# Twelve sine units in another order, and idle matmuls in TensorE's waits, in the prologue of a fused token tower

## The chip, the core and the metric

One core of a Trainium2 chip (trn2). The metric is the time of one execution on the device in microseconds (us). Three runs of the kernel before took 499.59, 500.31 and 502.34 us, a median of 500.31. The profile is of one execution of its own, which took 500.58 us; from its first to its last instruction (the span) it has 498.8 us.

## The reference

4 x 1024 token numbers go through three stages. Everything is float32.

```python
bits = (ids[..., None] & 2 ** arange(16) > 0); coords = 2 * bits - 1        # 16 per token
x = sin(30 * (coords @ w1.T + b1))      # 64 wide
x = sin(30 * (x @ w2.T + b2))
x = sin(30 * (x @ w3.T + b3))
h = (x @ wo.T + bo) * impulse * (ids != 0)                                  # 256 wide
# gated recurrence block on y = layernorm(h), with its own residuals
n = rmsnorm(y);  g, v, d = n @ Wg.T + bg, n @ Wv.T + bv, n @ Wd.T + bd
s[t] = a[t] * s[t-1] + sigmoid(g[t]) * tanh(v[t]);  a = 0.001 + 0.998 * sigmoid(d)
y = y + s;  n = rmsnorm(y);  y = y + (silu(n @ W_gate.T) * (n @ W_up.T)) @ W_out.T
h = h + y
# quantised feed-forward block: h + ffn(layernorm(h)), rounded to 1/256, GELU by 33 break points
```

## The kernel before

The 4096 tokens are eight chunks of 512, and each chunk goes through three stages, each one iteration behind the one before: iteration i makes the embedding, the recurrence and the normalisation of chunk i, the gate/up products (`gate_up`) and the out product (`swiglu_out`) of chunk i-1, and the feed-forward of chunk i-1 and i-2. Iterations 0 and 1 stand written out (`first == 0`, `first == 1`) and hold all one-time work: loading and splitting weights, and the sines. The others run in a loop of two, and a tail ends the last chunk. Each engine has its own instruction list, worked through strictly in its written order; between engines there are only semaphore waits. There is no planner: what is written first is done first.

**The sines.** Two chunks share one pass (their 64 channels lie side by side), so there are four pairs j and three layers, twelve units `(layer, j)`. A unit is `sine_product` on TensorE (a 512-column float32 matmul, two matmul records in the trace, L477), `turns_of` on ScalarE (bias and scale out of PSUM, L823), `reduce` on VectorE (subtract the whole turns, L1059 and L1061) and `sine` on ScalarE (L832). `UNITS` is the order in which all engines take them, and unit n+3 reuses unit n's buffer. A unit of layer 1 or 2 needs the sine of the layer below. The third unit of pair 0, `(2, 0)`, writes the input of the first embedding as well (L831, semaphore `x3_rdy`). Layer 0 needs bits, which VectorE takes out of the token numbers (L1045, L1049), four times 512 tokens.

Before the change the first six units stand in iteration 0, ahead of the first embedding, and the other six in iteration 1, one behind each of the six `gate_up` blocks (L589).

**Idle matmuls.** `keep_warm` (L460) issues matmuls whose result nobody reads: 128 columns of the identity, or 512 columns of a finished sine, also two records each. `WARM` says how many stand at each of seven places.

**The way of chunk 0, iteration 0:** `embed` (L482, four matmuls of 256 columns in two passes), its copy out (L862), statistics (L1155, L1160), two powers and small scalings on GpSimd (POOL, L388 to L402), `spread_scales` (L509), the scaled sines (L1178) split in a high and a low part (L897, L898, L1183, L1184), six folded products for gate, value and decay (L514, L515), six tanh (L909), the decay factor on POOL (L379) and the scan on VectorE (L1190) for each of two halves, transposes back (L637), a sum (L1273), squares (L924), a power on POOL (L428), a scaling (L1288), transposes (L520), high and low parts (L793, L1114). With those the gate/up products of iteration 1 start. Beside this way POOL computes the normalised `x` in four instructions (L410), and ScalarE and VectorE split the gate/up weights into high and low parts (L771, L1092), one half before the tanh and one half after.

**The way of iteration 1:** six `gate_up` blocks of twelve 512-column matmuls (L527), six `swiglu_out` of eight records (L543), folded products of chunk 1, sum and statistics of chunk 0's result (L1231 and on), a power on POOL (L420), its normalisation (L1196), transposes (L520), high and low parts, the transposes of the scan (L637), eight blocks of the feed-forward's first product (L527 with `wf`), with ScalarE's squares (L924) and roundings (L932) beside them; then iteration 2's gate/up products. ScalarE changes its table of functions once in there, for Gelu (L807).

Of the kernel before, what the change touches and what calls it, by code (L numbers as in the profile page):

```python
# [20 lines left out]
F32 = mybir.dt.float32  # L21
# [6 lines left out]
P = 128  # L28
CH = 512
# [25 lines left out]
def tower(nc, ids, ids_rows, w_sine, w_emb, impulse, vectors, w_gvd, w_gu, w_out, f_w1, f_w2, f_b2,  # L55
# [12 lines left out]
    with ExitStack() as ctx:  # L68
# [36 lines left out]
        st_w1 = arena[:, 14848:16896]  # L105
        assert used == 18944 and 5 * 1024 + 2048 + 3072 == 10240

        bits_i = arena[0:2 * BITS, 0:2048].bitcast(I32)
        bits_f = arena[0:2 * BITS, 0:2048].rearrange("p (j n) -> p j n", n=CH)
        turns = place["h3"][:, 0:3 * CH].rearrange("p (j n) -> p j n", n=CH)  # L110
        whole = place["h3"][:, 3 * CH:4 * CH]
# [10 lines left out]
        sw8 = sw[:].rearrange("p a n -> p (a n)").rearrange("p (s n) -> p s n", n=CH // 2)  # L122
        ffn = sb("ffn", [P, FF, CH], F32R)
        st_w2 = sb("st_w2", [P, FF * D])[:]
# [173 lines left out]
        def unit_bank(n):  # L298
            return mmb[n % 4] if n < EARLY else trb[1]

# [154 lines left out]
        def _(pe):  # L455
            def keep_warm(dst, n, moving=None):

                moving = ident[:] if moving is None else moving
                for _ in range(n):
                    pe.matmul(dst[:, 0:moving.shape[1]], ident[:], moving, start=True, stop=True)  # L460
# [3 lines left out]
            keep_warm(trb[1], WARM[0])  # L464
            pe.wait_ge(loads["tok"], NTOKLOAD)

            def sine_product(n):
# [7 lines left out]
                if n >= 4:  # L475
                    pe.wait_ge(s_tok_t, n - 3 if n < EARLY else n)
# [17 lines left out]
            def fold_weights(half):  # L494
# [3 lines left out]
                pe.wait_ge(s_tok_t, half + 3)  # L498
# [943 lines left out]
```

## Time and profile before

| | |
|---|---|
| median of three runs | 500.31 us (499.59 to 502.34) |
| profiled execution | 500.58 us, span 498.8 us |
| TensorE matmuls | busy 94% of the span, 2456 records |
| VectorE, ScalarE, POOL | busy 77%, 62%, 26% |
| mean granted TensorE clock | 0.979 of full speed |
| first embedding, first gate/up product, iteration 2's first gate/up product | start at 24.38, 51.92 and 111.48 us |

A row of the timeline has start and length in us, engine, line, operation, output and inputs, shapes, and the number of instructions in it; in brackets how long the engine had been idle and what ended that. Rows next to each other on one engine are merged, so that a long row may be several instructions. The granted clock is a share of 2.4 GHz: 0.50 is 1.2 GHz.

### The profile page before, as it was taken

How to read it: one execution, taken by the hardware profiler on the slowest of the kernel's cores; microseconds unless marked ns; L12 is line 12 of the kernel's file. 1: busy time of each engine (PE TensorE's matmuls, PEld its weight loads, DVE VectorE, ACT ScalarE, POOL GpSimd, SP SyncE). 2: the span in 40 equal slices, each digit the busy share in tenths (PEclk: the TensorE clock that was granted, in tenths of full speed). 3: DMA queues.
4: the chain of work that ended last, by engine and by line, in shares of the span. 5: the costliest groups of instructions: out<-in, count | busy, mean ns of one | idle time of the engine just before them, and what ended most of it. 6: DMA issues, size and time to landing. Idle time of an engine off the chain costs nothing. (4 is left out here: it accounts for less than half of the span.)

```text
span 498.8 us, 7298 instructions
## 1 busy us (share of the span) xinstructions
PE 471.2 (94%) x2456; PEld 397.3 (80%) x2456; DVE 386.5 (77%) x640; ACT 311.0 (62%) x492; POOL 130.3 (26%) x155
## 2 busy tenths in 40 slices
PE   7867999799999999999999999999999999899994
PEld 5544778578898889888898889888988888699993
DVE  5366567858988797879886989779887978768596
ACT  2375454499348954597439934894479644943880
POOL 1062150231522072206021332205220612000042
PEclk9887999899999999999999999999999999989999
DMA  7600000000001000100001000100010001000002
GB/s 231 245 1 1 1 1 0 0 2 1 1 1 43 1 1 1 43 0 0 0 6 37 0 0 0 42 0 0 0 42 0 0 0 42 0 1 2 1 0 84
DMA packets 7860, 10.35 MB, mean 21 GB/s; under 512 B 735, under 2 KB 6946, under 8 KB 7842
## 3 DMA queue, kind: packets, MB, share of 16 engines
q1 hardware_dynamic: 7842, 10.12, 6.1%
q8 instruction: 10, 0.16, 0.1%
q14 instruction: 8, 0.07, 0.0%
HBM read 5.93 MB, written 4.19 MB: 20 GB/s over the span
## 5 line engine op out<-in xcount | busy, mean ns | idle before, releaser
L543 PE MATMUL bank<-wout,sw 128*128 128x256 f32 x336 | 74.8, 379 | 0.0
L543 PEld LDWEIGHTS bank<-wout,sw 128*128 128x128 f32 x336 | 63.2, 190 | 8.9 <-issue 0.5
L527 PE MATMUL bank<-xt_a_hi,wgu_hi 128*128 128x512 f32 x168 | 69.6, 414 | 0.4 <-ACT arena L932 0.4
L527 PE MATMUL bank<-xt_a_lo,wgu_hi 128*128 128x512 f32 x168 | 65.5, 390 | 0.0
L527 PE MATMUL bank<-xt_a_hi,wgu_lo 128*128 128x512 f32 x168 | 65.5, 390 | 0.0
L1122 DVE TENSOR_TENSOR arena<-arena 128x1024 f32<-128x1024 f32 x29 | 36.5, 1259 | 22.3 <-ACT arena L808 22.3
L554 PE MATMUL bank<-wf_hi,ffn 128*128 128x256 f32 x192 | 46.2, 282 | 0.0
L554 PE MATMUL bank<-wf_lo,ffn 128*128 128x256 f32 x192 | 45.6, 279 | 0.0
L527 PE MATMUL bank<-xt_b_hi,wf_hi 128*128 128x512 f32 x112 | 44.9, 401 | 0.0
L527 PE MATMUL bank<-xt_b_lo,wf_hi 128*128 128x512 f32 x112 | 44.2, 395 | 0.0
L527 PE MATMUL bank<-xt_b_hi,wf_lo 128*128 128x512 f32 x112 | 44.2, 395 | 0.0
L872 ACT ACTIVATE arena<-bank 128x512 f32<-128x512 f32 x42 | 25.4, 604 | 26.7 <-PE bank L527 26.7
L932 ACT ACTIVATE arena<-bank,vecs 128x512 int16<-128x512 f32 x56 | 37.2, 680 | 6.3 <-PE bank L527 6.0
L1132 DVE SCALAR_TENSOR_TENSOR arena<-arena 128x1024 int32<-128x1024 f32 x32 | 39.5, 1234 | 0.6
L814 ACT ACTIVATE ffn<-arena 128x1024 fp32r<-128x1024 int32 x28 | 29.8, 1064 | 14.4 <-DVE arena L1132 14.4
L527 PEld LDWEIGHTS bank<-xt_a_hi,wgu_hi 128*128 128x128 f32 x168 | 31.6, 188 | 8.3 <-issue 1.0
L527 PEld LDWEIGHTS bank<-xt_a_hi,wgu_lo 128*128 128x128 f32 x168 | 31.6, 188 | 7.3 <-issue 1.0
L1125 DVE SCALAR_TENSOR_TENSOR arena<-arena 128x1024 f32<-128x1024 f32 x29 | 36.1, 1246 | 1.0
L527 PEld LDWEIGHTS bank<-xt_a_lo,wgu_hi 128*128 128x128 f32 x168 | 31.5, 188 | 6.7
L554 PEld LDWEIGHTS bank<-wf_hi,ffn 128*128 128x128 f32 x192 | 36.0, 188 | 0.4
L554 PEld LDWEIGHTS bank<-wf_lo,ffn 128*128 128x128 f32 x192 | 36.0, 188 | 0.1
L1211 DVE TENSOR_TENSOR sw<-arena,bank 128x512 f32<-128x512 f32 x42 | 28.9, 689 | 5.7 <-PE bank L527 1.9
(167 smaller groups left out, 1097.2 us busy)
## 6 DMA issues: line engine op xcount, KB each, us to landing
out<-arena SPq DMA_DIRECT2D x7, 512.0 KB, 2.9
arena<-w_gu SPq DMA_DIRECT2D x1, 1536.0 KB, 8.4
arena<-f_w SPq DMA_DIRECT2D x1, 1024.0 KB, 12.2
st_w<-f_w SPq DMA_DIRECT2D x1, 1024.0 KB, 14.1
arena<-w_gvd SPq DMA_DIRECT2D x1, 768.0 KB, 4.8
arena<-w_out SPq DMA_DIRECT2D x1, 768.0 KB, 10.1
out<-arena SPq DMA_DIRECT2D x2, 256.0 KB, 2.1
arena<-ids SPq DMA_DIRECT2D x2, 128.0 KB, 3.4
```

The lines of the kernel that those rows point to most:

```text
L527: mm = pe.matmul(dst, lhs, rhs, start=n == 0, stop=n == len(terms) - 1)
L543: mm = pe.matmul(dst, sw[:, a, rows_], wout[0][:, f, :], start=f == 0 and t % 2 == 0, stop=f == FS - 1 and t % 2 == 1, skip_group_check=True)
L554: mm = pe.matmul(mmb[use % 4][:, t % 2 * D:(t % 2 + 1) * D], ffn[:, b, t * P:(t + 1) * P], wf2[e][:, b, :], start=b == 0 and e == 0, stop= ...
L814: nc.scalar.activation(ffn[:, 2 * q:2 * q + 2].rearrange("p b n -> p (b n)"), grid[:, q % RG, 0].bitcast(I32), ACT.Copy, scale=1.0 / QUANT ...
L872: nc.scalar.activation(th[:, f % 2], mmb[(GU0 + 2 * f) % 4][:], ACT.Tanh, scale=0.5).then_inc(th_rdy[0], 1)
L932: nc.scalar.activation(num[:, b], src, ACT.Identity, bias=f1_b[:, b:b + 1]).then_inc(num_rdy[0], 1)
L1122: V.tensor_tensor(g[:, 1], g[:, 1], g[:, 0], ALU.subtract).then_inc(diff_rdy[0], 1)
L1125: V.scalar_tensor_tensor(out=g[:, 1], in0=g[:, 1], scalar=QUANT / SEG, in1=num2[:, q], op0=ALU.mult, op1=ALU.mult).then_inc(prod_rdy[0], 1)
L1132: V.scalar_tensor_tensor(out=g[:, 0].bitcast(I32), in0=g[:, 0], scalar=QUANT, in1=g[:, 1], op0=ALU.mult, op1=ALU.add).then_inc(interp_rdy[ ...
L1211: V.tensor_tensor(sw[:, f % RA], th[:, f % 2], up, ALU.mult).then_inc(sw_rdy[0], 1)
```

## The change

- `UNITS` is reordered: unit 3 is now `(0, 2)` and unit 4 `(2, 0)`; so the unit that frees the embedding is the fifth (`FIRST = 4`).
- Seven units instead of six stand in iteration 0 ahead of the scaled sines (units 5 and 6 behind the second half of `fold_weights`), three more in iteration 0 after the folded products (7 and 8 before the scan's transposes, 9 behind them), and the last two in iteration 1 behind chunk 1's folded products. None is left between the `gate_up` blocks.
- `WARM` becomes ten pairs: so many idle matmuls of 512 columns (the identity read four times) and so many of 128, all into one bank nobody reads. The eight of 128 ahead of unit 2 become two, the eight behind the folding transposes four; new ones stand behind each fold, behind `spread_scales`, between the new units and ahead of iteration 0's last transposes; the four of 512 behind the scan's transposes become three and one of 128, and in iteration 1 two and two of 512 become one.
- VectorE takes the fourth pair's bits after `reduce(4)`; `reduce(5)` moves from ahead of the folded weights' low parts to behind the scaled sines' low parts; `reduce(6)` to `reduce(9)` follow in iteration 0.
- The splitting of the out weights and of the second feed-forward weights moves into the `gate_up` stretch of iteration 1, where the six units were.
- The staging tiles change: the bits lie in `sw`, the turns in the second half of `grid`, two weight loads land in `num` and `h3`. No DMA is issued earlier or later.

```diff
-WARM = (7, 2, 2, 2, 4, 8, 6)
-UNITS = (0, 0), (0, 1), (1, 0), (2, 0), (0, 2), (0, 3), (1, 1), (1, 2), (1, 3), (2, 1), (2, 2), (2, 3)
-EARLY = 6
+WARM = (2, 1), (0, 2), (0, 4), (1, 2), (1, 0), (2, 2), (1, 2), (3, 1), (0, 3), (1, 0)
+UNITS = (0, 0), (0, 1), (1, 0), (0, 2), (2, 0), (0, 3), (1, 1), (1, 2), (1, 3), (2, 1), (2, 2), (2, 3)
+FIRST, EARLY, MID = 4, 7, 10
...
         def unit_bank(n):
-            return mmb[n % 4] if n < EARLY else trb[1]
+            return mmb[(0, 1, 0, 1, 0, 1, 0, 2, 3, 0, 2, 3)[n]]
...
+            def keep_warm(n):
+                for _ in range(WARM[n][0]):
+                    pe.matmul(trb[1][:], ident[:], ident[:].rearrange("p (o n) -> p o n", o=1).broadcast_to([P, NT, P]),
+                              start=True, stop=True)
+                for _ in range(WARM[n][1]):
+                    pe.matmul(trb[1][:, 0:P], ident[:], ident[:], start=True, stop=True)
...
                         sine_product(0)
                         sine_product(1)
-                        keep_warm(trb[1], WARM[5])
+                        keep_warm(1)
                         sine_product(2)
+                        sine_product(3)
                         pe.wait_ge(loads["small"], NSMALL)
                         pe.wait_ge(s_const, 9)
                         fold_transpose()
-                        keep_warm(trb[1], WARM[6])
-                        for n in range(3, EARLY):
-                            sine_product(n)
+                        keep_warm(2)
+                        sine_product(4)
                         fold_weights(0)
+                        keep_warm(3)
...
                     embed(i, first)
                     if first == 0:
                         fold_weights(1)
+                        sine_product(5)
+                        sine_product(6)
+                        keep_warm(4)
...
+                        pe.wait_ge(s_tok_t, MID)
                     for f in range(FS):
                         gate_up(i, first, f)
-                        if first == 1:
-                            sine_product(EARLY + f)
...
                 if first == 0:
-                    pe.wait_ge(s_tok_y, 4)
-                    keep_warm(trb[1], WARM[1], sines3[:, 0])
                     spread_scales(i)
+                    keep_warm(5)
...
+                if first == 0:
+                    wait(pe, gvd_th, i, 3)
+                    sine_product(EARLY)
+                    keep_warm(6)
+                    wait(pe, gvd_th, i, 4)
+                    sine_product(EARLY + 1)
...
                 if first == 1:
-                    wait(pe, h3_rdy, i - 1, 2)
-                    keep_warm(rowb[1], WARM[2], sines3[:, 0])
+                    for n in range(MID, len(UNITS)):
+                        wait(pe, gvd_th, i, n - MID + 3)
+                        sine_product(n)
+                    wait(pe, xs_rdy, i, 1)
+                    keep_warm(9)
                 if active(first, 1):
                     wait(pe, xn3_rdy, i - 1, 1)
                     to_columns(xn, t4_mm)
-                if first == 1:
-                    keep_warm(rowb[1], WARM[3], sines3[:, 0])
...
                 if first == 0:
-                    keep_warm(trb[1], WARM[4], sines3[:, 0])
+                    keep_warm(7)
+                    wait(pe, gvd_th, i, 5)
+                    sine_product(EARLY + 2)
+                    keep_warm(8)
...
             turns_of(0)
+            sine(0)
             turns_of(1)
-            sine(0)
             turns_of(2)
             sine(1)
+            turns_of(3)
             sine(2)
-            turns_of(3)
             turns_of(4)
             sine(3)
-            turns_of(5)
+            sine(4)
...
                     take_embedding()
-                    sine(4)
-                    folded_hi()
-                    sine(5)
+                    folded_hi(0)
+                    turns_of(5)
+                    folded_hi(1)
+                    turns_of(6)
...
                 if first == 0:
+                    sine(5)
+                    turns_of(7)
                     scaled_hi(0, "gu", st_gu, wgu, 1, norm_w[:, 1, 1:2])
-                    scaled_hi(1, "out", st_out, wout, None, 0.5)
-                    act.wait_ge(s_tok_y, EARLY)
-                    take_sines(i + 1, 1 - parity, pair_)
+                    turns_of(8)
                 if first == 1:
-                    scaled_hi(3, "w2", st_w2, wf2, None, 1.0)
+                    for n in range(MID, len(UNITS)):
+                        turns_of(n)
...
                     ins.then_inc(sq_rdy[0], 1)
+                if first == 0:
+                    sine(6)
+                    act.wait_ge(s_tok_y, FIRST + 1)
+                    take_sines(i + 1, 1 - parity, pair_)
+                    turns_of(9)
...
+                    if first == 1:
+                        if b < 2:
+                            sine(MID + b)
...
                         first_stats()
+                        scale_biases()
+                        folded_lo(0)
+                        scaled_sines()
+                        folded_lo(1)
+                        scaled_sines_lo()
                         reduce(5)
-                        scale_biases()
-                        folded_lo()
-                        scaled_sines()
-                        scaled_sines_lo()
                         split_lo(1, st_gu, wgu, 0)
...
                 if first == 0:
                     split_lo(1, st_gu, wgu, 1)
+                    reduce(6)
                 if first == 1:
-                    for half in range(2):
-                        half_lo(5, st_w2, wf2, 1.0, half)
+                    for n in range(MID, len(UNITS)):
+                        reduce(n)
```

## Rows read from the trace of the kernel before

**Rows 1.** The page: the granted clock in 40 slices of the span, in tenths.
```profile
PEclk9887999899999999999999999999999999989999
```

**Rows 2.** The windows table: stretch, length, busy time per engine, granted clock, DMA share.
```profile
6.10:13.60 7.50, 7.47 (x21) 4.92 (x22) 5.66 (x12) 1.89 (x3) 0.00 (x0) 1.00 0.97 358
17.00:20.40 3.40, 3.40 (x15) 3.17 (x16) 0.61 (x2) 0.15 (x1) 0.00 (x0) 0.50 1.08 352
52.00:84.30 32.30, 32.30 (x136) 25.08 (x136) 20.74 (x37) 15.89 (x26) 6.72 (x10) 1.00 0.00 1
```

**Rows 3.** The timeline from 7 to 24 us, rows of the first sine units.
```profile
7.96 1.91 PE L477 MATMUL bank<-arena,sine_weights 32*128 32x512 f32 x2
...
9.57 0.69 DVE L1061 SCALAR_TENSOR_TENSOR arena<-arena 128x512 f32<-128x512 f32 x1
9.80 3.78 PE L460 MATMUL bank<-ident 128*128 128x128 f32 x16
...
10.50 0.62 ACT L832 ACTIVATE sines<-arena 128x512 f32<-128x512 f32 x1
...
13.38 1.13 PE L477 MATMUL bank<-sines,sine_weights 128*128 128x512 f32 x2
...
16.52 0.63 ACT L832 ACTIVATE sines<-arena 128x512 f32<-128x512 f32 x1 [0.77 <-DVE arena L1061]
...
17.28 2.76 PE L460 MATMUL bank<-ident 128*128 128x128 f32 x12
...
19.84 1.31 PE L477 MATMUL bank<-sines,sine_weights 128*128 128x512 f32 x2
...
23.23 0.63 ACT L831 ACTIVATE arena<-arena 64x512 f32<-64x512 f32 x1 [0.24 <-DVE arena L1061]
```

**Rows 4.** The timeline from 28 to 35 us: a power on POOL, the first folded product.
```profile
28.63 1.42 POOL L391 TENSOR_TENSOR scales<-pin,expo 128x4 f32<-128x4 f32 x1
...
34.05 0.75 PE L514 MATMUL bank<-xs_main,wc_main 128*128 128x512 f32 x1 [2.96 <-DVE xs_rest L1184]
```

**Rows 5.** The timeline from 34 to 52 us, the way to the first gate/up product.
```profile
34.50 1.82 DVE L1092 SCALAR_TENSOR_TENSOR wgu_lo<-arena,vecs,wgu_hi 128x1536 fp32r<-128x1536 f32 x1 [0.60 <-ACT wgu_hi L771]
...
39.75 1.02 POOL L379 TENSOR_SCALAR arena<-arena 128x512 f32<-128x512 f32 x1 [1.30 <-ACT arena L909]
40.80 1.22 DVE L1190 TENSOR_TENSOR_SCAN arena<-arena 128x512 f32<-128x512 f32 x1 [0.52 <-POOL arena L379]
...
42.08 1.97 PE L637 MATMUL bank<-ident,arena 128*128 128x128 f32 x8 [3.47 <-DVE arena L1190]
...
46.96 1.01 POOL L428 TENSOR_TENSOR r<-pin,expo 128x4 f32<-128x4 f32 x1
...
49.21 1.09 PE L520 MATMUL bank<-ident,arena 128*128 128x128 f32 x8
...
51.92 0.47 PE L527 MATMUL bank<-xt_a_hi,wgu_hi 128*128 128x512 f32 x1
```

**Rows 6.** One line's instructions: durations in ns min/median/max, first and last start in us.
```profile
L410 POOL TENSOR_SCALAR arena<-arena,nmean,scales x32: 551/558/2062, 32.1 to 397.0; 128x256 f32<-128x256 f32 x32
```

**Rows 7.** The timeline of TensorE: a unit between gate/up blocks, folded products of chunks 1, 2.
```profile
54.76 1.02 PE L477 MATMUL bank<-sines,sine_weights 128*128 128x512 f32 x2
...
55.85 0.40 PE L527 MATMUL bank<-xt_a_hi,wgu_lo 128*128 128x512 f32 x1
...
84.36 0.58 PE L514 MATMUL bank<-xs_main,wc_main 128*128 128x512 f32 x1
...
138.55 0.59 PE L514 MATMUL bank<-xs_main,wc_main 128*128 128x512 f32 x1
```

**Rows 8.** The timeline from 96 to 112 us: iteration 1's end, iteration 2's first product.
```profile
96.91 1.29 DVE L1273 SCALAR_TENSOR_TENSOR arena<-bank,arena 128x512 f32<-128x512 f32 x2 [1.14 <-PE bank L637]
...
109.07 1.08 ACT L793 ACTIVATE xt_a_hi<-bank 128x512 fp32r<-128x512 f32 x2
...
111.48 0.49 PE L527 MATMUL bank<-xt_a_hi,wgu_hi 128*128 128x512 f32 x1 [0.38 <-ACT arena L932]
```

More of the change, by code:

```diff
@@ L104, in tower @@
         st_gu = arena[:, 11776:14848]
-        st_w1 = arena[:, 14848:16896]
+        st_w1 = place["num"]
         assert used == 18944 and 5 * 1024 + 2048 + 3072 == 10240
[L108 to L111, printed above, removed]
+        turns = place["grid"][:, 4 * CH:7 * CH].rearrange("p (j n) -> p j n", n=CH)
+        whole = place["grid"][:, 7 * CH:8 * CH]
         wt = sb("sine_weights", [P, 3 * P])
@@ L455, in _ @@
         def _(pe):
[L456 to L460, printed above, removed]
+            def keep_warm(n):
[4 more added lines that the diff above has]
+                    pe.matmul(trb[1][:, 0:P], ident[:], ident[:], start=True, stop=True)
             pe.wait_ge(s_const, 4)
-            keep_warm(trb[1], WARM[0])
+            keep_warm(0)
             pe.wait_ge(loads["tok"], NTOKLOAD)
@@ L874, in body @@
                         if first == 1:
[L875 to L878 removed]
+                            if f == 1:
+                                scaled_hi(1, "out", st_out, wout, None, 0.5)
+                            if f < 2:
+                                sine(EARLY + 1 + f)
                             if f == 3:
                                 scaled_hi(2, "w1", st_w1, wf1, None, QUANT)
+                            if f == 4:
+                                scaled_hi(3, "w2", st_w2, wf2, None, 1.0)
                         if f == 0 and active(first, 0):
                             take_embedding()
[L883 removed]
+                        if f == 2 and active(first, 0):
+                            if first == 1:
+                                act.wait_ge(s_tok_y, MID)
                             take_sines(i + 1, 1 - parity, pair_ if parity == 0 else (pair_ + 1) % NPAIR)
@@ L936, in body @@
                         hi_parts(i, t3_mm, xta, t3_hi)
+                        if first == 0:
+                            sine(7)
                     if active(first, 1) and b % 2 and b < 4:
@@ L939, in body @@
                 if active(first, 1):
+                    if first == 1:
+                        act.wait_ge(s_tok_y, len(UNITS))
                     grid_values(i - 1, 1)
@@ L1042, in _, with take_bits @@
             dve.wait_ge(s_mask, 2)
-            for j in range(NPAIR):
+            def take_bits(j):
                 cols = slice(j * CH, (j + 1) * CH)
@@ L1081, in _ @@
             reduce(4)
+            take_bits(3)
             def scale_biases():
@@ L1213, in body @@
                             first_stats()
-                        if first == 1:
-                            reduce(EARLY + f)
-                            if f in (3, 4):
-                                half_lo(4, st_w1, wf1, QUANT, f - 3)
+                        if first == 1 and f in (3, 4):
+                            half_lo(4, st_w1, wf1, QUANT, f - 3)
+                        if first == 1 and f == FS - 1:
+                            half_lo(5, st_w2, wf2, 1.0, 0)
+                            half_lo(5, st_w2, wf2, 1.0, 1)
                         if active(first, 2):
@@ L1276, in body @@
                     split_lo(1, st_gu, wgu, 1)
+                    reduce(6)
                 if first == 1:
-                    for half in range(2):
-                        half_lo(5, st_w2, wf2, 1.0, half)
+                    for n in range(MID, len(UNITS)):
+                        reduce(n)
                 if active(first, 2):
@@ L1289, in body @@
                     ins.then_inc(xn2_rdy[0], 1)
+                if first == 0:
+                    reduce(7)
                 if active(first, 1):
@@ L1293, in body @@
                     lo_parts(i, t3_hi, xta, t3_lo)
+                if first == 0:
+                    reduce(8)
+                    reduce(9)
                 if active(first, 1):
```

55 lines of the change are left out of this document (26 added, 29 removed).

## The prediction

> **What bounds the kernel now.** I read the page first: TensorE is busy 94% of the span, far ahead of the others, and four of the first eight clock slices are below 9, and one of the other 32 [rows 1]. Then the windows table, in stretches cut where the clock changes: from 52 to 84.3 TensorE is busy 32.30 of 32.30 us at full clock, so any matmul taken out there is time won; from 17.0 to 20.4 the granted clock is 0.50, the 1.2 GHz level [rows 2]. Last the timeline of the prologue, asking of each piece of work what it had waited for. Loop and tail run the same instructions before and after, so the question is only how much earlier iteration 2's first gate/up product starts, now at 111.48 [rows 8].
>
> A warning on the clock: the windows table says 1.00 from 6.1 to 13.6, but the 16 records of idle matmuls at 9.80 take 3.78 us, 0.236 each, as the 12 at 17.28 do (2.76 us, 0.230) where the table says 0.50 [rows 2, 3]. The opening runs at half clock too; durations decide. It was down again behind waits of about 3 us: 2.96 us before the first folded product, 3.47 us before the scan's transposes, whose eight records take 1.97 us where the like eight at 49.21 take 1.09 [rows 4, 5].
>
> **Part 1, units 0 to 4: the first embedding comes earlier.** It waits for the sine of (2,0), done at 23.23 + 0.63 = 23.86. Unit (1,0) took 16.52 + 0.63 - 13.38 = 3.77 us from product to sine, unit (2,0) 23.86 - 19.84 = 4.02. Between them TensorE worked off idle matmuls at half clock: (2,0) could have begun at 17.15 and began at 19.84; (1,0) began at 13.38, straight behind the sixteen records [rows 3]. These idle matmuls are the chain now.
>
> After: two idle matmuls end near 10.7; the first sine, now done at 10.50 + 0.62 = 11.12 because its reduction (to 9.57 + 0.69) stands behind the fourth pair's bits and its ScalarE list has another copy first, follows the reduction at once and is done near 10.85, and (1,0) starts at 11.05, 2.3 us earlier. It now probably runs wholly at half clock: 1.91 us as the product at 7.96, instead of 1.13 [rows 3]. Its sine also stands behind the copy of the new unit 3 on ScalarE, about 0.35 us. So it ends at 11.05 + 3.77 + 0.78 + 0.35 = 15.95. Unit (2,0) starts at about 16.15, or at 16.75 if the folding transposes and four idle matmuls (eight records of 0.21) run at half clock; I take 16.4. Then 3.6 to 4.0 us: its sine at 20.1, gain 3.8. Both ends: 19.5 if the clock comes up near 13.6 as before (gain 4.4), 21.3 if (2,0) too is at half clock (2.5). The first fold and the next fillers (1.56 and 1.3 us) fit behind that product while its sine is made.
>
> **Part 2, embedding to folded products.** `reduce(5)` leaves the place beside POOL's first power. That power took 1.42 us there and 1.01 us at 46.96, where VectorE ran nothing against it [rows 4, 5]: 0.4 us. TensorE's new queue (fold 1.5, units 5 and 6 0.86 each, one idle matmul 0.86) is done 0.15 us late for `spread_scales`, so I count 0.25. The two long and two short idle matmuls behind it (2.15 us) end before the folded products can start, 2.96 us behind it. At half clock all of these double and would stand in the way: a rival below.
>
> **Part 3, folded products to first gate/up product (34.05 to 51.92): nothing won.** At full clock the folded products end sooner, and the scan's transposes take 1.09 instead of 1.97 us [rows 5]. Against it stand three things.
>
> First, `reduce(5)` now runs straight ahead of the 1.82 us weight split, and VectorE leaves POOL no pause while POOL makes `x`. One of its four instructions took 2.062 us against a median of 0.558 [rows 6]; it lay beside that split, and the decay at 39.75, which overlaps a two-input VectorE instruction, took 1.02 us [rows 5]. I let one POOL instruction slip in between two VectorE instructions; then the second scan ends at 41.6, 0.4 us sooner than now (40.80 + 1.22).
>
> The GPSIMD Engine Reference of the Trainium skill (section 1, Specifications) says that POOL shares its SBUF interfaces with VectorE and contends with VectorE instructions that have two SBUF inputs. The slow rows agree that this happens; they do not say what wins between two such instructions in a row. By the rule taken strictly, POOL waiting out the whole row, the sum would be 0.9 us smaller.
>
> Without slipping in, worked out from rows: `x` ends behind the split and the multiply that follows it, the first decay behind that, the second behind the first scan of 1.22, and the second scan ends at 42.5, 0.5 us later than now.
>
> Second, product 9 waits for sine 6, which waits for `reduce(6)`, which stands on VectorE behind the second weight split. Counting from the transposes' end: two sums (1.15), split 1.82, reduction 1.15 (0.43 and the 0.69 of line 1061), sine 0.63, product 1.03; then three short idle matmuls, 0.64, ahead of the last transposes. They start 0.7 us after their input is there, taking back most of what the full clock gave. Third, the embedding of chunk 1 (1.8 us) still follows them and ends as late as the low parts.
>
> My count with the scan at 41.6: transposes 42.5, sums 43.65, split 45.35, reduction 46.5, sine 47.15, product 48.25, idle 48.9, transposes 49.95, embedding 51.75, against 51.92 now. But TensorE still idles about 1.6 us ahead of the transposes and as long ahead of product 9; a clock that drops there costs 0.65 to 1.5 us. I count a loss of 0.1, bounds +0.7 and -1.6.
>
> **Part 4, the gate/up stretch: 5.2 us.** From the unit's product at 54.76 to the second gate/up matmul at 55.85 are 1.09 us; one regular step is 0.23, so a unit costs 0.86 and six cost 5.2 us. Cross-check: this stretch took 84.36 - 51.92 = 32.44 us, the same work one iteration on 138.55 - 111.48 = 27.07, a difference of 5.4 [rows 5, 7, 8]. What comes in instead is on other engines: two weight splits on ScalarE (1.5 and 1.9) and one on VectorE (2 x 1.2), where copies, sines and reductions of six units (6 x 1.3 and 6 x 1.15) go. ScalarE is busy 15.89 of 32.3 us there [rows 2]. The out weights must be split when the third block of 12 x 0.23 ends, 8.3 us after the first product; behind the second block's tanh (4.4 us after it) come 0.6 and 1.5, so they are ready after 6.5. VectorE's 2.4 us of splits stand ahead of the scaled sines, which are then ready 1.4 us before TensorE asks. If these covers failed: up to 1.5 us. No moved step carries a DMA, and SP's and POOL's lists stay as they are.
>
> **Part 5, rest of iteration 1: about zero.** Without two 512-column idle matmuls at half clock the scan's transposes no longer run late: VectorE's sum, now held 1.14 us by them, follows at once [rows 8]. But two sines (0.63 each) enter ScalarE's list between the roundings, and there ScalarE is the chain: it runs without a break from the squares to the high parts at 109.07, and iteration 2's first product waits for those [rows 8]. +1.1 - 1.25 = -0.1. Both stand ahead of Gelu, so no table change is added. TensorE, 1 us ahead there, hides the two products.
>
> **Sum.** 3.8 + 0.25 - 0.1 + 5.2 - 0.1 = 9.0 us. Against the profiled execution's 500.58 that is 491.6; that execution lies 0.27 above the median, so I predict 491.3.
>
> **Rivals.**
> 1. *The handoff of chunk 0 loses* (clock drops in a wait of part 3, POOL held out strictly): for it, two waits of 1.6 us remain and VectorE's row has no pause; against it, the waits are half as long as those that now end at half clock. Price 1.0 to 2.4 us: 493.0.
> 2. *The clock stays low through unit (2,0)*: the sixteen unbroken records behind which the clock came up at 13.4 are gone, and a wait and a 32-row product stand in their place. Gain of part 1 2.5, and 0.6 more lost to fold and fillers at half clock: 493.2 to 494.5.
> 3. *The clock comes up earlier*, since the opening idle matmuls now are longer (3.85 us against 3.36 at half clock): 0.8 for the first product and 0.8 for (1,0): 489.7.
> 4. *The gate/up stretch does not shorten*, ScalarE or VectorE becoming its bound: 496.5. Against it, ScalarE's 50% share.
> 5. *Slower*: idle matmuls at half clock stand in front of the work. Deciding point: the clock is 0.50 when the first fold starts, near 17, and stays there until the folded products. Then fillers, fold, embedding and units queue for 11 us instead of 6 ahead of `spread_scales`, and the idle ones behind it take 4.3: the folded products start at about 40.6, 6.6 us later than now. 500.6 + 6.6 - 5.2 + 0.1 = 502.1. Against it, the clock now comes up at 20.4 behind unbroken work from 16.9 on, and this queue is unbroken too.
> 6. *It doesn't do what it says*: the units leave the stretch but the waits are not filled at the right time. That is 1 and 2 together: 495.5.
>
> **Chances.** Forecast 0.52 (own range 489.5 to 492.6); rival 1 0.17; rival 2 0.10; rival 3 0.10; rival 4 0.03; rival 5 0.03; rival 6 0.05. The range to 0.8: 488.9 to 494.8. What this kernel's measurement can tell from no change is about 0.5%, 2.5 us: faster means under 497.8. That holds for all but rival 5 and part of rival 4; parts 1 and 4 are each past it alone. Faster 0.92, same 0.05, slower 0.03.
>
> **What would show it.** Part 1: the 64-row sine of (2,0) ends between 19.5 and 21.3. Part 2: POOL's first power takes about 1.0 us. Part 3: from first folded to first gate/up product about 18 us, transposes and products there at 1.00. Part 4: no sine products between gate/up blocks, the stretch to chunk 1's folded products 27.1 us. Part 5: 27 us from there to iteration 2's first product, which lies near 102.5. I am wrong if loop or tail change length, if a granted clock of 0.50 lasts beyond 20 us, or if TensorE waits inside the gate/up stretch.

## The result: 494.94 us, 6 us gained where 9 were forecast

The changed kernel takes 494.94 us (median of four, 493.50 to 495.93); in the same session the kernel before took 501.16. The ratio is 0.9876, 95% interval 0.9834 to 0.9917. The forecast was 491.3, range 488.9 to 494.8: the direction was right, the size too large by half, and the time lies 0.1 us above the range. Profile to profile it is 500.58 against 494.51, a gain of 6.1; the spans are 498.8 and 492.6.

The page after, granted clock in 40 slices, answers to [rows 1]:
```profile
PEclk9999999799999999999999999999999999989999
```
The prologue's low slices are gone but one; the 8 near the end stands in both kernels. The first slices deceive, as before: the trace's first record of the clock comes at 18.08. The windows table after (stretch, length, busy time by engine, clock, DMA), for [rows 2]:
```profile
8.00:18.00 10.00, 10.00 (x23) 4.85 (x22) 6.25 (x16) 4.30 (x7) 0.00 (x0) 1.00 1.03 392
50.24:77.31 27.07, 27.07 (x124) 22.93 (x125) 18.49 (x31) 12.74 (x18) 5.92 (x10) 1.00 0.00 1
86.35:93.18 6.83, 5.91 (x18) 5.05 (x19) 5.72 (x10) 3.30 (x11) 1.24 (x2) 0.50 0.00 0
```
The first of these says 1.00, but the eight records of idle matmuls at 15.33 below take 0.24 us each, the half-clock length of [rows 3]. The second is the gate/up stretch, now without a gap. The third is new: 6.8 us at 0.50 in iteration 1.

The timeline after, first sine units ([rows 3]), first power on POOL and first folded product ([rows 4]):
```profile
10.85 2.07 PE L479 MATMUL bank<-sines,sine_weights 128*128 128x512 f32 x2
12.85 2.07 PE L479 MATMUL bank<-sw,sine_weights 32*128 32x512 f32 x2
...
15.33 1.91 PE L462 MATMUL bank<-ident 128*128 128x128 f32 x8
17.04 1.54 PE L479 MATMUL bank<-sines,sine_weights 128*128 128x512 f32 x2
...
20.66 0.63 ACT L842 ACTIVATE arena<-arena 64x512 f32<-64x512 f32 x1 [0.77 <-DVE arena L1092]
...
25.69 1.04 POOL L391 TENSOR_TENSOR scales<-pin,expo 128x4 f32<-128x4 f32 x1
...
31.25 0.47 PE L515 MATMUL bank<-xs_main,wc_main 128*128 128x512 f32 x1 [1.05 <-DVE xs_rest L1216]
```
The sine of (2,0) ends at 21.29 instead of 23.86, with everything up to 18 us at half clock. The way to the first gate/up product ([rows 5]):
```profile
39.02 1.09 PE L645 MATMUL bank<-ident,arena 128*128 128x128 f32 x8 [1.64 <-DVE arena L1222]
...
45.92 2.48 POOL L431 TENSOR_TENSOR arena<-arena 128x1024 f32<-128x1024 f32 x1 [1.25 <-DVE arena L1323]
...
46.21 2.73 DVE L1092 SCALAR_TENSOR_TENSOR arena<-arena 128x512 f32<-128x512 f32 x1
46.84 1.08 ACT L804 ACTIVATE xt_a_hi<-bank 128x512 fp32r<-128x512 f32 x2 [0.36 <-PE bank L521]
47.08 1.89 PE L484 MATMUL bank<-wemb,arena 65*128 65x256 f32 x8
...
48.87 1.28 DVE L1146 TENSOR_TENSOR xt_a_lo<-bank,xt_a_hi 128x512 fp32r<-128x512 f32 x2
...
50.24 0.47 PE L528 MATMUL bank<-xt_a_hi,wgu_hi 128*128 128x512 f32 x1 [1.27 <-issue]
```
Line 1092 is the second instruction of `reduce(7)`. It takes 0.69 us where POOL is still and 2.73 us here, beside POOL's sum x2 + h. The low parts stand behind it on VectorE, and TensorE idles 1.27 us until they are there. Iteration 1 ([rows 7, 8]):
```profile
77.31 0.59 PE L515 MATMUL bank<-xs_main,wc_main 128*128 128x512 f32 x1
...
84.90 1.09 PE L521 MATMUL bank<-ident,arena 128*128 128x128 f32 x8 [1.88 <-DVE arena L1228]
87.27 1.97 PE L645 MATMUL bank<-ident,arena 128*128 128x128 f32 x8 [1.28 <-DVE arena L1222]
...
93.91 0.69 ACT L954 ACTIVATE arena<-bank,vecs 128x512 int16<-128x512 f32 x1 [0.87 <-PE bank L528]
...
105.36 0.49 PE L528 MATMUL bank<-xt_a_hi,wgu_hi 128*128 128x512 f32 x1 [0.50 <-ACT arena L954]
```
TensorE idles 1.88 us, then 1.28 us; the clock falls at 86.35, and the products for ScalarE's line 954 come at half clock, so that ScalarE waits 0.87 us for one of them.

Cut at the same instructions, the profiled executions give this ledger in us. Each stage is the difference of two times in the timeline; "rest" goes from iteration 2's first gate/up product to the end of the span. The rows under "after" are the experiments.

| kernel | median | (2,0)'s sine ends | to folded products | to gate/up | to chunk 1's folded | to iteration 2's gate/up | rest |
|---|---|---|---|---|---|---|---|
| before | 501.2 | 23.9 | 10.2 | 17.9 | 32.4 | 27.1 | 387.3 |
| after | 494.9 | 21.3 | 10.0 | 19.0 | 27.1 | 28.1 | 387.3 |
| `reduce(7)` later | 492.9 | 20.9 | 10.5 | 17.6 | 27.1 | 28.0 | 387.5 |
| POOL's sum later | 492.0 | 20.8 | 10.0 | 17.6 | 27.0 | 26.8 | 387.5 |
| iteration 1 filled | 494.0 | 20.6 | 10.0 | 19.0 | 27.0 | 26.8 | 389.1 |
| no idle before (2,0) | 493.7 | 20.2 | 10.0 | 19.0 | 27.1 | 27.1 | 386.5 |
| 128 rows | 490.5 | 17.9 | 9.4 | 19.6 | 28.7 | 26.8 | 386.4 |
| filled further | 494.1 | 20.8 | 10.0 | 19.0 | 27.1 | 26.8 | 386.3 |
| no idle after the opening | 495.2 | 20.0 | 9.4 | 20.5 | 28.3 | 27.7 | 386.9 |
| `reduce(7)` + fill | 491.5 | 20.1 | 10.0 | 17.6 | 27.1 | 26.9 | 386.4 |
| all three | 488.7 | 17.7 | 9.4 | 18.3 | 27.1 | 26.8 | 388.0 |
| all three, fewer idle | 489.4 | 18.2 | 11.0 | 18.3 | 27.1 | 26.8 | 387.1 |
| before, 128 rows | 496.7 | 20.7 | 9.8 | 17.4 | 32.4 | 27.1 | 387.5 |
| zeroed, 32 rows | 494.4 | 21.1 | 10.0 | 19.4 | 27.1 | 27.6 | 387.3 |

Executions of one kernel differ by up to 4.2 us, so kernels one microsecond apart are told apart by their stages. The ratios below are to the kernel before, timed in the same session, with the 95% interval in brackets.

### The profile page after: what moved, and what is told of

It is laid out like the page before. It is cut to its first block and busy times, and to the rows that moved or that the text cites. A ratio compares the mean times of both kernels' runs of the same rounds, so it can differ in the third digit from the quotient of the medians.

```text
span 492.6 us, 7287 instructions
## 1 busy us (share of the span) xinstructions
PE 469.4 (95%) x2450; PEld 393.5 (80%) x2450; DVE 390.8 (79%) x640; ACT 310.3 (63%) x492; POOL 126.3 (26%) x155
## 5 line engine op out<-in xcount | busy, mean ns | idle before, releaser
L528 PE MATMUL bank<-xt_a_hi,wgu_hi 128*128 128x512 f32 x168 | 67.9, 404 | 1.8 <-issue 1.3
L1238 DVE SCALAR_TENSOR_TENSOR arena<-arena,bank 128x512 f32<-128x512 f32 x42 | 28.5, 679 | 6.7 <-ACT arena L883 5.9
```

Source lines behind the costliest of these rows:

```text
L528: mm = pe.matmul(dst, lhs, rhs, start=n == 0, stop=n == len(terms) - 1)
L1238: V.scalar_tensor_tensor(out=th[:, f % 2], in0=th[:, f % 2], scalar=1.0, in1=gate, op0=ALU.add, op1=ALU.mult).then_inc(sg_rdy[0], 1)
```

## The experiments

**What held the gate/up products.** On VectorE, in iteration 0:
```diff
+                if active(first, 1):
+                    interpolate(i - 1, 0)
+                if active(first, 0):
+                    lo_parts(i, t3_hi, xta, t3_lo)
                 if first == 0:
                     reduce(7)
-                if active(first, 1):
-                    interpolate(i - 1, 0)
-                if active(first, 0):
-                    lo_parts(i, t3_hi, xta, t3_lo)
-                if first == 0:
                     reduce(8)
```


> Only `reduce(7)` moves, on VectorE, from ahead of chunk 0's low parts to behind them. Theory (POOL's two-input sum x2 + h holds the second instruction of `reduce(7)` for 2.73 us instead of 0.69, and the low parts stand behind it): the low parts start right behind the high parts, near 47.2 instead of 48.87, the first gate/up product then waits for the embedding alone and starts 17.7 us behind the first folded product instead of 18.99; 493.6 us, 1.3 under the changed kernel. Rival (the low parts are not the gate: another wait, of the embedding or of the copy of unit 9, ends as late): 18.9 and 494.9 us. Second rival (`reduce(7)` then holds the first tanh on ScalarE by way of sine 7, and the gate/up stretch gives it back): 17.7 for this stage, but 27.1 + 1.0 us for the gate/up stretch and 494.7.

The same question by the other engine, POOL's list changed and VectorE's as it was:
```diff
                     wait(pool, xn2_rdy, i, 1)
+                    if first == 0:
+                        wait(pool, t3_lo, i, KD)
                     nc.gpsimd.tensor_tensor(place["x2"], place["x2"], place["h"], ALU.add).then_inc(hx_rdy[0], 1)
```


> VectorE's list is that of the changed kernel; in the first iteration only, POOL's sum x2 + h waits until both low parts are there. Theory (that sum holds VectorE): with nothing on POOL beside it the second instruction of `reduce(7)` takes 0.69 us in its old place, the low parts start near 47.1, the first gate/up product 17.7 us behind the first folded product instead of 18.99; 493.6 us. Rival (the 2.73 us have another cause, such as a wait inside the instruction or a neighbour on ScalarE): the instruction stays over 2 us, the stage at 18.9, 494.9 us.

Timeline with `reduce(7)` moved:
```profile
46.03 2.38 POOL L431 TENSOR_TENSOR arena<-arena 128x1024 f32<-128x1024 f32 x1 [1.26 <-DVE arena L1323]
...
47.59 1.29 DVE L1146 TENSOR_TENSOR xt_a_lo<-bank,xt_a_hi 128x512 fp32r<-128x512 f32 x2 [1.64 <-ACT xt_a_hi L804]
...
48.98 0.47 PE L528 MATMUL bank<-xt_a_hi,wgu_hi 128*128 128x512 f32 x1
```
Timeline with POOL's sum moved:
```profile
45.71 0.69 DVE L1094 SCALAR_TENSOR_TENSOR arena<-arena 128x512 f32<-128x512 f32 x1
...
48.41 2.44 POOL L433 TENSOR_TENSOR arena<-arena 128x1024 f32<-128x1024 f32 x1 [4.24 <-DVE xt_a_lo L1148]
...
48.64 2.77 DVE L1094 SCALAR_TENSOR_TENSOR arena<-arena 128x512 f32<-128x512 f32 x1
```
Both give 17.6 us for the stage, 1.4 less. In the second, `reduce(7)` takes its 0.69 us in its old place, and the stretched instruction is now the same line of `reduce(8)`, which runs beside POOL's sum there: the hold goes with POOL. The low parts, which have one of their two inputs in PSUM, run beside the sum at their usual length (first run). The times are 492.85 and 492.01 us, the ratios 0.9842 [0.9804, 0.9881] and 0.9837 [0.9796, 0.9877]; that is as the theory said. The second's profile gains 1.2 us more because in that execution the clock did not fall in iteration 1.

**What the fall in iteration 1 costs.** `WARM[9]` from (1, 0) to (3, 0), and one 512-column idle matmul between the two sets of transposes:
```diff
                     to_columns(xn, t4_mm)
+                if first == 1:
+                    pe.matmul(rowb[1][:], ident[:], ident[:].rearrange("p (o n) -> p o n", o=1).broadcast_to([P, NT, P]),
+                              start=True, stop=True)
```


> Iteration 1 of TensorE's list gets three more 512-column idle matmuls: two more ahead of the transposes of chunk 0's normalised rows, one between these and the scan's transposes. Theory (after 1.88 and 1.28 us of idling the clock fell at 86.35 and stayed at 0.50 to 93.18; the first products of `wf` at half clock kept ScalarE waiting 0.87 us): the granted clock stays 1.00 from 77 to 100, the scan's transposes take 1.05 instead of 1.97 us, ScalarE's wait of 0.87 is gone, and the stage from chunk 1's folded products to iteration 2's first gate/up product is 27.2 us instead of 28.05; 494.1 us. Rival (ScalarE's list, with two sines of 0.63 in it, is long enough by itself): clock up, but 28.0 and 494.9 us. Second rival (the idle matmuls stand in front of the transposes): 28.5 or more, 495.4 us.

```profile
86.56 1.09 PE L648 MATMUL bank<-ident,arena 128*128 128x128 f32 x8 [0.42 <-DVE arena L1225]
...
91.95 0.67 ACT L957 ACTIVATE arena<-bank,vecs 128x512 int16<-128x512 f32 x1
...
103.38 0.72 PE L528 MATMUL bank<-xt_a_hi,wgu_hi 128*128 128x512 f32 x1 [1.19 <-ACT arena L957]
103.90 0.63 PE L528 MATMUL bank<-xt_a_hi,wgu_lo 128*128 128x512 f32 x1
```
In this timeline the transposes take 1.09 us and ScalarE's wait is gone. The stage takes 26.8 us, as in the run with POOL's sum moved, where no idle matmul was added but the clock happened to stay up. So that fall cost 1.3 us, more than the 0.87 I had read off: the first product for ScalarE, behind its squares, is sooner too. But here the clock fell at the next wait (0.63 us a product at 103.90), and the next stage took 28.7 us instead of 27.1. The time is 494.01 us, 0.9863 [0.9828, 0.9899]. I had not expected that, and one execution doesn't show that the fill brought it about: with POOL's sum moved the clock stayed up through waits of 1.88, 1.28 and 1.21 us at these three places.

One more, ahead of chunk 2's embedding:
```diff
+                if first == 1:
+                    bank_free(pe, i + 1, first + 1, GU0)
+                    pe.matmul(mmb[GU0 % 4][:], ident[:], ident[:].rearrange("p (o n) -> p o n", o=1).broadcast_to([P, NT, P]),
+                              start=True, stop=True)
```


> As the run that filled iteration 1 with three more idle matmuls, and one more 512-column idle matmul at the end of iteration 1, ahead of the embedding of chunk 2. There the clock fell at 103.5, after 1.19 us of waiting for the high parts, and the next stage took 28.67 us instead of 27.05, which ate the 1.27 won. Theory (the fall only moved to the next wait): no fall between 20 and 420, 26.8 us from chunk 1's folded products to iteration 2's first gate/up product and 27.05 from there to the next folded products; 493.5 us, 1.4 under the changed kernel. Rival (a fall of the clock comes anyway, at another wait): one period at 0.50 before 130, one of the two stages 1 us or more longer, 494.0 to 494.9. Second rival (the added one stands in front of the embedding, and gate/up starts late): 27.5 for the first of the two, 494.2.

```profile
76.81:103.60 26.79, 25.64 (x108) 17.70 (x106) 21.80 (x38) 19.89 (x36) 6.86 (x7) 1.00 0.00 1
103.60:130.66 27.06, 27.06 (x125) 22.94 (x125) 23.05 (x35) 17.84 (x25) 8.91 (x10) 1.00 0.00 1
```
The windows table shows the theory in the profiled execution (491.72 us), but the median is 494.08, 0.989 [0.985, 0.9929]: other executions were up to 3.6 us longer, and where they lost it is not recorded. By the time alone this fill is unproven. The profiles speak for it: in iteration 1 the clock fell in six of the seven profiles of the changed kernel and of its variants without this fill, and in none of the five with it.

**Why the clock came up late.** Two runs. First the four short idle matmuls before (2,0) left out:
```diff
-WARM = (2, 1), (0, 2), (0, 4), (1, 2), (1, 0), (2, 2), (1, 2), (3, 1), (0, 3), (1, 0)
+WARM = (2, 1), (0, 2), (0, 0), (1, 2), (1, 0), (2, 2), (1, 2), (3, 1), (0, 3), (1, 0)
```


> The four 128-column idle matmuls between the folding transposes and the product of unit (2,0) are left out. Theory (at half clock they took 1.7 us and the product, whose input was there at 16.23, began at 17.04 because of them): the product begins near 16.3, the 64-row sine ends near 20.5 instead of 21.3, and the first folded product comes at 30.5 instead of 31.25; 494.2 us. Rival (they are what brings the clock up at 18.08; without them it comes up one step later, near 21.5, and the first fold, its fillers and the embedding run at half clock): the sine ends at 20.5 all the same, the first folded product comes at 31.0 to 32.5, and 494.9 to 496 us.

```profile
9.93 2.07 PE L479 MATMUL bank<-sines,sine_weights 128*128 128x512 f32 x2 [0.39 <-ACT sines L843]
...
15.37 2.08 PE L479 MATMUL bank<-sines,sine_weights 128*128 128x512 f32 x2 [0.74 <-ACT sines L843]
...
19.52 0.63 ACT L842 ACTIVATE arena<-arena 64x512 f32<-64x512 f32 x1 [0.77 <-DVE arena L1092]
```
From the first (1,0) product to the product of (2,0) it is 5.44 us instead of 6.19, as expected; but that product takes 2.08 us instead of 1.54, and to the end of the sine it is 10.22 us against 10.44. The idle matmuls cost 0.75 us, and the product behind them is 0.54 us shorter. The clock came up at 18.28, not near 21.5 as the rival had it, so these four are not what brings it up. The time is 493.65 us, 0.9871 [0.9833, 0.9909].

Second, the rows of the first-layer products (the last line goes to POOL, the two before it to VectorE; "..." stands for lines left out):
```diff
-        wt1 = wt1[0:2 * BITS]
...
-                    src = bits_f[:, j]
+                    pe.wait_ge(s_pad, 2 if j < 2 else 4)
+                    src = sw[:, j]
...
+            for part in (slice(32, 64), slice(64, P)):
+                V.memset(sw[part, 0:2], 0.0).then_inc(s_pad, 1)
...
+                nc.gpsimd.memset(sw[part, 2:4], 0.0).then_inc(s_pad, 1)
```


> The first-layer products (units (0,0) to (0,3)) use all 128 rows: the rows from 32 up are zero in the weights already and are now zeroed in the moving tile too; nothing else changes, and each product still has 512 columns. Theory (between 6 and 15 TensorE's records in the changed kernel follow one another without a gap over 0.4 us, and still the clock stays at 0.50 to 18.1; before, it came up at 13.59 behind sixteen records of 128-row idle matmuls; what differs are the 32-row products in between): the granted clock is 1.00 by 14.7 at the latest, the product of (2,0) runs at full clock, its 64-row sine ends 8.8 to 9.6 us after the first (1,0) product instead of 10.4, and the time is 494.0. Rival (the short waits on ScalarE and VectorE keep the clock down, whatever the rows): it comes up near 18 as now, 10.4, 494.9. Second rival (the zeroing delays the first bits on VectorE): product 0 starts later than 6.5, 495.5.

with its control, the zeroing and its waits alone:

> Control for the 128-row products: the same zeroing on VectorE and POOL and the same waits for it, but the first-layer products use 32 rows as in the changed kernel. Theory (the rows decide, not the zeroing or its waits): the clock is at 0.50 from 10 to 16 at least, unit (2,0)'s sine ends near 20.6 to 21.3, 494.0 to 495.5 us as the changed kernel. Rival (the zeroing or what it shifts brings the clock up): clock 1.00 from about 7 on, the sine near 17.9, 490.5 us.

Timeline of the 128-row kernel:
```profile
10.25 1.13 PE L483 MATMUL bank<-sines,sine_weights 128*128 128x512 f32 x2 [1.39 <-ACT sines L847]
11.21 1.02 PE L483 MATMUL bank<-sw,sine_weights 128*128 128x512 f32 x2
...
14.07 1.13 PE L483 MATMUL bank<-sines,sine_weights 128*128 128x512 f32 x2 [0.73 <-ACT sines L847]
...
17.28 0.63 ACT L846 ACTIVATE arena<-arena 64x512 f32<-64x512 f32 x1 [0.77 <-DVE arena L1098]
...
46.97 0.47 PE L532 MATMUL bank<-xt_a_hi,wgu_hi 128*128 128x512 f32 x1 [1.27 <-issue]
...
48.09 0.63 PE L532 MATMUL bank<-xt_a_hi,wgu_lo 128*128 128x512 f32 x1
```
Timeline of the control:
```profile
10.89 2.08 PE L484 MATMUL bank<-sines,sine_weights 128*128 128x512 f32 x2
...
20.50 0.63 ACT L847 ACTIVATE arena<-arena 64x512 f32<-64x512 f32 x1 [0.77 <-DVE arena L1099]
```
Windows of the opening: the 128-row kernel, then the kernel with POOL's sum moved (32 rows):
```profile
6.90:17.00 10.10, 7.98 (x30) 4.50 (x29) 8.10 (x20) 5.58 (x9) 0.00 (x0) 1.00 1.02 388
```
```profile
4.70:8.00 3.30, 2.42 (x7) 0.78 (x5) 2.99 (x7) 0.62 (x1) 0.00 (x0) 1.00 0.73 185
8.10:18.20 10.10, 9.78 (x22) 5.10 (x22) 6.12 (x16) 3.63 (x7) 0.00 (x0) 0.50 1.03 390
```
With 128 rows TensorE is busy for less of the opening (at full clock its records are shorter), and the clock is up from 6.85. The sine of (2,0) ends 7.7 us after the (1,0) product starts, better than the theory's 8.8 to 9.6. The time is 490.47 us, 0.9808 [0.9773, 0.9843]. In the control the (1,0) product still takes 2.08 us, the sine ends at 21.1, and the time is 494.44 us, 0.9889 [0.9842, 0.9935]: the rows did it. What they decide is whether the clock stays up. In seven of the nine profiles of the changed kernel and its variants with 32 rows it had come up even earlier (at 4.5 to 6.3) and was back at 0.50 by 7.9 to 9.7; in the other two the opening ran at half clock throughout; in all nine the clock was at 0.50 to 16.5 or longer. In the three with 128 rows it was up from 6.3 to 6.9 on and past 19. The 128-row kernel even paid 1.6 us for a fall of the clock at 47.81, behind the 1.27 us that `reduce(7)` costs.

The way from the folded products to gate/up is 0.4 us longer in the control than in the changed kernel, and 0.6 us with 128 rows. The second scan ends 8.2 and 8.4 us after the first folded product there, instead of 7.7. Why stays open: POOL's normalisation of `x` took 5.31 us instead of 3.29 with 128 rows, but 3.30 in the control.

The same edit in the kernel before the change, with the moving tile in `arena`:

> The kernel before the change with 128-row first-layer products and nothing else (the rows above 32 zeroed in the moving tile). Theory (32-row products are why the clock stays low in the opening of both kernels): clock up near 7 and still up at 16, all sixteen records of idle matmuls at 0.107 us and done near 10.1, sine of (2,0) at 18.0 to 19.5 instead of 23.86; gate/up stretch 32.4 as before; 495.5 to 497 us. So with this one edit the kernel before stands about where the changed kernel stands, and part 1 of the change is worth under 1.5 us on top of it. Rival (in the kernel before, the sixteen records of idle matmuls bring the clock up already and decide its fall at 17.0 too): sine of (2,0) at 21.5 to 23.5, 498.5 to 500.

```profile
11.91 1.02 PE L481 MATMUL bank<-sines,sine_weights 128*128 128x512 f32 x2
...
20.02 0.63 ACT L835 ACTIVATE arena<-arena 64x512 f32<-64x512 f32 x1 [0.43 <-DVE arena L1067]
```
The time, 496.70 us, 0.9932 [0.9908, 0.9955], is the theory's; the end of the sine, 20.7, lies between theory and rival. In that execution the opening ran at half clock to 10.65, later than the theory's 7, and then the clock stayed up (no fall at 17.0). On top of this edit the change is still worth some 6 us (496.70 against 490.47, from two sessions), as it is without it.

**What the idle matmuls are worth.**
```diff
-WARM = (2, 1), (0, 2), (0, 4), (1, 2), (1, 0), (2, 2), (1, 2), (3, 1), (0, 3), (1, 0)
+WARM = (2, 1), (0, 0), (0, 0), (0, 0), (0, 0), (0, 0), (0, 0), (0, 0), (0, 0), (0, 0)
```


> Units in the new order and out of the gate/up stretch, but no idle matmul is left after the three of the opening. Theory (the idle matmuls hold the clock up from 18 to 77 and pay for themselves): the sine of (2,0) ends near 20.5, the granted clock is 0.50 for at least 10 us between 20 and 50, the folded products come 1 us later than now (32.3) and the first gate/up product 21 us behind them instead of 19; gate/up 27.07; 497 us, 2 over the changed kernel and still 4 under the kernel before. Rival (waits decide that stretch, and TensorE at half clock still ends ahead of them): 18.9 to 19.2 us from folded to gate/up, 494.5 to 495.2.

```profile
29.47 0.77 PE L515 MATMUL bank<-xs_main,wc_main 128*128 128x512 f32 x1 [2.96 <-DVE xs_rest L1216]
...
46.87 3.62 PE L484 MATMUL bank<-wemb,arena 65*128 65x256 f32 x8
```
The time is 495.19 us, 0.9906 [0.9871, 0.9941], which can't be told from that of the changed kernel. The clock and the stage to gate/up (20.5 us) are near the theory's, the time is the rival's. Folded products and embedding run at half clock, and the stages to gate/up and to chunk 1's folded products lose 1.5 and 1.2 us. But without idle matmuls in the queue the folded products start at 29.5, against 30.0 to 31.4 in the 32-row kernels that keep them. Put together, what filling the waits won is too small for these runs to show: in the profiles iteration 2's first gate/up product starts 0.5 us later without it (105.88 against 105.36). The rest of the change won the time.

**The repairs together.** First two, `reduce(7)` and the fills, then all three, then all three without the seven idle matmuls ahead of the first embedding:

> `reduce(7)` behind the low parts, and the four added idle matmuls of iteration 1. Theory (the two losses lie in different stages and add up): 17.6 us from the first folded to the first gate/up product (1.38 won), 26.8 from chunk 1's folded products to iteration 2's first gate/up (1.27 won), no fall of the clock behind; 492.3 us. Rival (ScalarE's list or the embedding becomes the bound in iteration 1 when it starts sooner): 27.5 or more there, 493.2.

> The three repairs together: 128-row first-layer products, `reduce(7)` behind chunk 0's low parts, four more idle matmuls in iteration 1. With the 128-row products alone the clock was up from 6.85 and the sine of (2,0) ended at 17.91, but POOL's sum again held `reduce(7)` (2.73 us), TensorE waited 1.27 us for the low parts, the clock fell at 47.81 and the gate/up stretch took 28.68 us. Theory (that fall hung on this wait): clock 1.00 from 7 to 420, sine of (2,0) near 17.9, 18.2 us from the first folded to the first gate/up product, gate/up 27.05, 26.8 behind it; 490.5 - 1.4 - 1.6 = 487.5 us. Rival (the longer waits of 2.3 us ahead of the scan's transposes and 1.7 ahead of product 9 bring a fall at another place): one fall before 110, 488.5 to 489.5.

> The three repairs, and the idle matmuls ahead of the product of (2,0) (four short) and of the first embedding (one long, two short) left out. Theory (with 128-row products the clock is up by itself there, and TensorE waits for the sines anyway, so these seven neither help nor stand in the way): sine of (2,0) within 0.3 us of that of the other kernel, clock up throughout, 487.5 us. Rival (they hold the clock): a fall between 14 and 21, first folded products 0.5 to 1.5 us later, 488 to 489.

Windows of the second of these, in the stages of the ledger:
```profile
6.45:27.09 20.64, 17.57 (x65) 9.88 (x63) 15.01 (x40) 14.53 (x26) 5.27 (x9) 1.00 0.71 256
27.09:45.34 18.25, 14.28 (x63) 9.38 (x63) 14.01 (x20) 11.88 (x24) 9.86 (x8) 1.00 0.01 2
...
72.41:99.20 26.79, 25.66 (x109) 17.70 (x107) 21.82 (x38) 19.93 (x36) 6.86 (x7) 1.00 0.00 1
```
With two repairs the time is 491.52 us, 0.9833 [0.9798, 0.9869], and by the stages the losses add up as expected. With three it is 488.72 us, 0.9773 [0.9744, 0.9802], below the changed kernel's 0.9876 with the intervals apart. Every stage came as the theory gave it, but the time lies 1.2 us above the theory's and within the rival's range: the rest is 0.7 us longer than in the changed kernel, with a fall of the clock at 477 that neither foresaw. With fewer idle matmuls it is 489.38 us, 0.9785 [0.9753, 0.9817], not to be told from the three by the time, but its timeline shows the rival:
```profile
14.37 1.13 PE L483 MATMUL bank<-sines,sine_weights 128*128 128x512 f32 x2 [1.62 <-ACT sines L854]
...
18.25 2.21 PE L488 MATMUL bank<-wemb,arena 65*128 65x256 f32 x8 [1.47 <-ACT arena L853]
20.26 2.77 PE L506 MATMUL bank<-arena 128*128 128x384 f32 x4
```
TensorE idles 1.62 and 1.47 us, the clock falls at 19.9 (the fold of 1.45 us takes 2.77), and the stage is 1.6 us longer. In that execution the seven idle matmuls would probably have paid; the fastest of its six executions, 487.03 us, was as fast as any with them (487.39 to 490.08).

## Why the prediction was wrong

Gains in us, by the profiled executions; forecast and measured total are 9.0 and 6.1.

| part | forecast | measured | |
|---|---|---|---|
| 1, to the sine of (2,0) | 3.8 | 2.6 | too large by 1.2 |
| 2, to the folded products | 0.25 | 0.23 | right, power 1.04 us |
| 3, to gate/up | -0.1 | -1.1 | a hold not seen |
| 4, gate/up stretch | 5.2 | 5.4 | right |
| 5, to iteration 2 | -0.1 | -0.9 | the clock |

**Part 1** failed in "Unit (2,0) starts at about 16.15, or at 16.75 ... I take 16.4. Then 3.6 to 4.0 us". It began at 17.04, behind idle matmuls at half clock that cost 0.75 us, and took 4.25. That is rival 2's gain of 2.5, priced right at a chance of 0.10: the sixteen records had been replaced, in my own words, by "a wait and a 32-row product", and the runs show that the row count was the point. I treated a record of a busy TensorE as a record that keeps the clock up, whatever its rows. That the number meets rival 2's so closely is luck: with the same opening code five other profiles gave 20.1 to 20.9, and about half a microsecond of the 21.29 is this execution's opening at half clock throughout.

**Part 3** failed in "Third, the embedding of chunk 1 (1.8 us) still follows them and ends as late as the low parts". The count of TensorE's queue held: 17.70 us from the first folded product to the end of the embedding by the count, 17.72 by the rows (48.97 - 31.25). The low parts were the error: they ended 1.2 us behind the embedding (50.15 against 48.97). I followed `reduce(5)` and `reduce(6)` but not `reduce(7)`, and of POOL and VectorE I asked only how long POOL waits. That question I had answered about right: the second scan ended 7.72 us after the first folded product, where I counted 7.55 with POOL slipping in and 8.45 without. Rival 1 had the place and the price (1.0 to 2.4) by luck, since neither of its mechanisms came: the clock stayed up in this stage, and POOL did slip in. The Trainium skill has the rule on a page that I had not weighed: "SBUF — State Buffer", section "SBUF: two separate sides", says that of a GpSimd instruction that reads SBUF and a VectorE instruction with two SBUF inputs the one that starts first has the shared ports to its end. The trace agrees: POOL's sum began 0.29 us ahead, and VectorE's instruction ended 0.54 us behind it (0.56 in the run where POOL's was moved). The other order is there too: POOL's power at 43.21 began 0.11 us behind the same line of `reduce(6)` and took 1.45 us, where it takes 1.01 at 46.96 in the kernel before.

**Part 5** failed in "TensorE, 1 us ahead there, hides the two products". VectorE's sum came 1.2 us sooner, as forecast (1.1), and the two sines took their 1.25. But the clock, which I had held up through waits of 1.9 and 1.3 us, fell, the transposes and products ran at half clock, and ScalarE waited 0.87 us for one of these. Without the fall the stage took 26.8 us, a gain of 0.3. No rival had this fall in iteration 1. The time is near rival 6 (1 and 2 together, 495.5, chance 0.05), but only its half on part 1 came by its own mechanism; the range stopped short of it.

**Parts 2 and 4** held by their own reasons: no sine product stands between gate/up blocks, and the stretch has the length of the loop's.

## What to carry to other kernels

When a two-input VectorE instruction is moved, look at what POOL runs at its new place as closely as at what stands behind it on VectorE; one overlap stretched it fourfold and moved a stage by 1.4 us. Before filling waits with idle matmuls, look at the rows of the matmuls already there. Zero-padded operands cost TensorE no time (at full clock a first-layer product took 1.02 us with 128 rows, 1.12 with 32) and kept the clock up, while the idle matmuls alone won nothing measurable. And where a fill keeps the clock up, check the next wait: in one execution the clock fell there instead.

## Not expected of the hardware

In the same places and with the same 512 columns, first-layer products with 32 rows left the granted clock at 0.50 with TensorE busy 9.78 of 10.10 us, and 128-row products had it at 1.00 with 7.98 of 10.10. Whether the clock fell at a given wait differed between executions of the same instructions: with iteration 1's list on TensorE unchanged the stage took 28.1 and 28.0 us in two profiles (the clock down for 6.8 us), 27.6, 27.1 and 26.8 in three (down for half as long), and 26.8 in one without a fall. What decides between them stays open.
